# A state-space and mixture-of-experts layer: scatters without a chain, grouped small operations, and GpSimd's product in two halves

### Which function is being tuned?

```python
def _L0_attn_ref(x, ...):                      # x is 4 x 1024 x 256
    h = x * rsqrt(mean(x * x) + EPS) * norm_scale
    xs, res = split(h @ w_in, 2)               # 512 channels each
    res = silu(res)
    xs = silu(_causal_depthwise_conv(xs, conv_w, conv_b))
    delta, B, C = split(xs @ w_xproj, [dt_rank, dt_rank + N])
    delta = softplus(delta @ w_dt + b_dt)
    deltaA = exp(delta[..., None] * A)         # N = 16 states for each channel
    deltaBx = (delta * xs)[..., None] * B[:, :, None, :]
    ys = scan(deltaA, deltaBx)                 # y[t] = a[t] * y[t-1] + b[t], along time
    y = einsum('blcn,bln->blc', ys, C)
    return x + ((y + xs * D) * res) @ w_out
def _L0_ffn_ref(hidden_states, ...):           # 8 experts, 2 for each of 4096 tokens
    normed = hidden_states * rsqrt(var + 1e-08) * norm_weight
    shared = maximum(normed @ sw1 + sb1, 0) @ sw2 + sb2
    probs = sigmoid(flat @ router_w.T)
    scores, idx = top_k(probs, 2)
    w = scores / (sum(scores) + 1e-06)
    # routed: sum over the two experts of w * (relu(flat @ ew1[e] + eb1[e]) @ ew2[e] + eb2[e])
    return shared + routed
x = layernorm(x + _L0_attn_ref(x, ...))
x = layernorm(x + _L0_ffn_ref(x, ...))
```

### What was edited?

The product with B of a step is issued as two instructions of 128x1024, each with a count of its own, and the scans of the first two tiles wait for the first count only. The waits that count products elsewhere count two for each step. VectorE's small operations for the normalization, the choice of experts and the rows stand in three groups behind tiles (8, 0), (11, 0) and (14, 0) of the step table, where before nearly each had a tile of its own. In the expert stage GpSimd no longer waits for the scatter before, each of con_dram's two parts has two spare rows in place of one, and rows of other experts go to a spare row that belongs to the block's parity. VectorE copies a block's four numbers (hold_meta) after adding the first bias of that block, and computes its row numbers and weights (meta) one turn later, just ahead of add_b2 of the same block.

```diff
@@ -88,7 +88,7 @@
     rows_dram = nc.dram_tensor("rows_dram", [ROWS, ROW], F32).ap()
 
 
-    CON = T + 1
+    CON = T + 2
     con_dram = nc.dram_tensor("con_dram", [TOPK * CON, O], F32).ap()
 
 
@@ -222,7 +222,8 @@
         hT = sb("hT", [P, 2, HC, P])
         eo = sb("eo", [P, 2, O])
         eb = sb("eb", [P, 2, O])
-        wt = sb("wt", [P, 2, 3])
+        mt = sb("mt", [P, 2, 4])
+        wt = sb("wt", [P, 2, 4])
         dest = sb("dest", [P, 2, 1], U32)
         eb2_s = sb("eb2_s", [P, E, O])
         zero = sb("zero", [P, ROW])
@@ -423,7 +424,7 @@
             nc.gpsimd.memset(ones[:], 1.0).then_inc(s_c2, 1)
             nc.gpsimd.iota(exp_no.rearrange("p (s e) -> p s e", s=NSUB), pattern=[[0, NSUB], [1, E]], base=0,
                            channel_multiplier=0, allow_small_or_imprecise_dtypes=True).then_inc(s_c2, 1)
-            nc.gpsimd.iota(tok[:], pattern=[[P, NSUB]], base=1, channel_multiplier=1,
+            nc.gpsimd.iota(tok[:], pattern=[[P, NSUB]], base=2, channel_multiplier=1,
                            allow_small_or_imprecise_dtypes=True).then_inc(s_c2, 1)
             nc.gpsimd.iota(base, pattern=[[REGION, E]], base=0, channel_multiplier=0,
                            allow_small_or_imprecise_dtypes=True).then_inc(s_c2, 1)
@@ -460,9 +461,11 @@
                     pool.wait_ge(b_here[f], 64 * (k + 1))
                 if Q >= NX:
                     pool.wait_ge(y_acc, summed(Q - NX))
-                nc.gpsimd.tensor_tensor(X[:, Q % NX], rep[:, g % 2, 1],
-                                        B4[:, f:f + 1, :].broadcast_to([P, NR, TC]),
-                                        ALU.mult).then_inc(bx_ready, 1)
+                for h in range(2):
+                    r = slice(h * (NR // 2), (h + 1) * (NR // 2))
+                    nc.gpsimd.tensor_tensor(X[:, Q % NX, r], rep[:, g % 2, 1, r],
+                                            B4[:, f:f + 1, :].broadcast_to([P, NR // 2, TC]),
+                                            ALU.mult).then_inc(bx_ready, 1)
 
             def scatter(k, part):
 
@@ -496,9 +499,8 @@
                     nc.gpsimd.memset(zero[:], 0.0).then_inc(s_base, 1)
 
 
-            def hand_out(i, par, turn):
-
-                after(pool, eo_out[1 - par], (turn + par) * 16)
+            def hand_out(i, par):
+
                 pool.wait_ge(eo_ready, i + 1)
                 settled(pool)
                 nc.gpsimd.indirect_dma_start(
@@ -507,12 +509,12 @@
 
             def one_pass(t):
                 for par in range(2):
-                    hand_out(t * 2 + par, par, t)
+                    hand_out(t * 2 + par, par)
 
             one_pass(0)
             with pool.Fori(1, NBLK // 2) as t:
                 one_pass(t)
-            hand_out(NBLK - 1, 0, NBLK // 2)
+            hand_out(NBLK - 1, 0)
 
 
             for k in range(NT):
@@ -542,7 +544,7 @@
 
             def load_b(k, f):
                 sp.wait_ge(bcw_done, 16 * (k + 1))
-                after(sp, bx_ready, (k - 1) * NQ + NQ - NF + f + 1)
+                after(sp, bx_ready, 2 * ((k - 1) * NQ + NQ - NF + f + 1))
                 for i in range(NG):
                     row = i * NF + f
                     sp.dma_start(B4[i * GJ:(i + 1) * GJ, f, :],
@@ -564,7 +566,7 @@
             def load_rep(k, c):
                 g = k * CH + c
                 sp.wait_ge(ud_out[c % 2], 16 * (g // 2 + 1))
-                after(sp, bx_ready, (g - 2) * NF + NF)
+                after(sp, bx_ready, 2 * ((g - 2) * NF + NF))
                 after(sp, dA_ready, ((g - 2) * NF + NF) * NR)
                 src = ud_dram[k % 2, c].rearrange("(r j) w t -> j w r t", j=GJ)
                 for i in range(NG):
@@ -694,7 +696,7 @@
             stage3_over(sp)
             for k in range(NT):
                 for j in range(TOPK):
-                    rows = con_dram[1 + j * CON + k * TC:1 + j * CON + (k + 1) * TC, :]
+                    rows = con_dram[2 + j * CON + k * TC:2 + j * CON + (k + 1) * TC, :]
                     sp.dma_start(con[:, k, j], rows.rearrange("(s p) d -> p s d", p=P)).then_inc(con_here[k], 16)
             for k in range(NT):
                 sp.wait_ge(fin_ready, k + 1)
@@ -1011,8 +1013,9 @@
 
             def scan(k, q, r):
                 Q = k * NQ + q
+                if r % (NR // 2) == 0:
+                    dve.wait_ge(bx_ready, 2 * Q + r // (NR // 2) + 1)
                 if r == 0:
-                    dve.wait_ge(bx_ready, Q + 1)
                     if k % HALVES:
                         dve.wait_ge(carry_done, (k // HALVES) * NQ * NR + (q + 1) * NR)
                 dve.wait_ge(dA_ready, Q * NR + r + 1)
@@ -1166,14 +1169,13 @@
                          (2, 2): [(residual, -1, 0)], (3, 0): [(residual, -1, 1)],
                          (3, 1): [(add_rows, -2, 1, 0)], (3, 2): [(add_rows, -2, 1, 1)],
                          (3, 3): [(stats, -1, 0), (stats, -1, 1)], (4, 0): [(stats, -1, 2)], (4, 1): [(stats, -1, 3)],
-                         (4, 2): [(moments, -1)], (4, 3): [(variances, -1)], (7, 3): [(inverses, -1)],
-                         (8, 0): [(biases, -1)], (10, 3): [(prob_one, -1)], (11, 0): [(prob_inverse, -1)],
-                         (11, 1): [(equal, -1)], (11, 2): [(greater, -1)], (11, 3): [(ties, -1)],
-                         (12, 0): [(beaten, -1)], (12, 1): [(ranks, -1)], (12, 2): [(chosen, -1)], (12, 3): [(tops, -1)],
-                         (13, 3): [(pick_all, -1)], (14, 0): [(sums, -1)],
-                         (14, 1): [(add_rows, -1, 0, 0), (slot_rows, -1)], (14, 2): [(add_rows, -1, 0, 1), (score_sum, -1)],
-                         (14, 3): [(score_eps, -1)], (15, 0): [(score_inverse, -1)], (15, 1): [(weights, -1)],
-                         (15, 2): [(experts, -1)]}
+                         (4, 2): [(moments, -1)], (4, 3): [(variances, -1)],
+                         (8, 0): [(inverses, -1), (biases, -1)],
+                         (11, 0): [(part, -1) for part in (prob_one, prob_inverse, equal, greater, ties, beaten, ranks,
+                                                           chosen, tops)],
+                         (14, 0): [(part, -1) for part in (pick_all, sums, slot_rows, score_sum, score_eps, score_inverse,
+                                                           weights, experts)],
+                         (14, 1): [(add_rows, -1, 0, 0)], (14, 2): [(add_rows, -1, 0, 1)]}
 
             def parts(k, at):
                 late = []
@@ -1244,43 +1246,53 @@
                                             bias.unsqueeze(2).broadcast_to([P, HC // 2, P]),
                                             ALU.add).then_inc(hb_ready, 1)
 
+            def hold_meta(i, par, turn):
+
+                dve.wait_ge(xb_here[par], turn * 16 + 16)
+                if not isinstance(i, int) or i >= 2:
+                    dve.wait_ge(m_link, i * 2 - 2)
+                nc.vector.tensor_copy(mt[:, par, :], xb[:, par, D:D + 4]).then_inc(meta_done, 1)
+
             def meta(i, par, turn):
 
                 e = dve.value_load(block_exp[0:1, ds(i, 1)], min_val=0, max_val=E - 1)
-                dve.wait_ge(xb_here[par], turn * 16 + 16)
+                dve.wait_ge(meta_done, i + 1)
                 after(dve, eo_out[par], turn * 16)
-                nc.vector.tensor_tensor(wt[:, par, 0:1], xb[:, par, D + 3:D + 4], exp_no[:, ds(e, 1)], ALU.not_equal)
-                nc.vector.tensor_tensor(wt[:, par, 1:2], xb[:, par, D + 1:D + 2], xb[:, par, D:D + 1],
-                                        ALU.subtract).then_inc(m_link, 1)
-                dve.wait_ge(m_link, i + 1)
+                nc.vector.tensor_tensor(wt[:, par, 0:1], mt[:, par, 3:4], exp_no[:, ds(e, 1)], ALU.not_equal)
+                nc.vector.tensor_tensor(wt[:, par, 1:2], mt[:, par, 1:2], mt[:, par, 0:1], ALU.subtract)
+                nc.vector.tensor_scalar(wt[:, par, 3:4], mt[:, par, 2:3], float(par), None, ALU.max).then_inc(m_link, 1)
+                dve.wait_ge(m_link, i * 2 + 1)
                 nc.vector.scalar_tensor_tensor(out=wt[:, par, 2:3], in0=wt[:, par, 0:1], scalar=wt[:, par, 1:2],
-                                               in1=xb[:, par, D:D + 1], op0=ALU.mult, op1=ALU.add)
+                                               in1=mt[:, par, 0:1], op0=ALU.mult, op1=ALU.add)
                 nc.vector.scalar_tensor_tensor(out=dest[:, par, :], in0=wt[:, par, 0:1], scalar=float(CON),
-                                               in1=xb[:, par, D + 2:D + 3], op0=ALU.mult,
-                                               op1=ALU.add).then_inc(meta_done, 1)
+                                               in1=wt[:, par, 3:4], op0=ALU.mult, op1=ALU.add).then_inc(m_link, 1)
 
             def add_b2(i, par, turn):
                 e = dve.value_load(block_exp[0:1, ds(i, 1)], min_val=0, max_val=E - 1)
                 dve.wait_ge(B_done, i + 1)
                 nc.vector.tensor_tensor(eb[:, par, :], psP[:, 1, 0:O], eb2_s[:, e, :], ALU.add).then_inc(eb_ready, 1)
 
-            meta(0, 0, 0)
```

(11 more changed lines are left out.)

### Where does the old version spend its time?

The page is one execution under the profiler, slowest core; times in us unless marked ns, Lnnn a source line. Parts: engine busy times, 40 slices in busy tenths (PEclk is TensorE's granted clock), DMA queues, the critical chain, the costliest instruction groups (busy, mean ns, idle before and its releaser), DMA issues. The chain is left out here.

```text
span 1988.4 us, 24368 instructions
## 1 busy us (share of the span) xinstructions
PE 1591.9 (80%) x6945; PEld 988.9 (50%) x6946; DVE 1301.1 (65%) x2057; ACT 945.8 (48%) x1795; POOL 895.9 (45%) x416
## 2 busy tenths in 40 slices
PE   4286687888897888877888858869999999999980
PEld 2021223534533534524525414758877888887770
DVE  3088999899899899999899999222222222222226
ACT  2477665567565567665576543212222222222223
POOL 0385876586585586686586672111011111011114
PEclk9699897797897797997897878879999999999995
DMA  4552643353353353353353340764444444444437
GB/s 131 123 153 50 153 117 86 91 133 86 91 133 82 95 131 72 106 132 87 80 133 86 99 113 6 236 201 144 156 158 158 150 149 154 156 157 158 158 111 256
DMA packets 136951, 252.14 MB, mean 127 GB/s; under 512 B 15313, under 2 KB 68418, under 8 KB 136754
## 3 DMA queue, kind: packets, MB, share of 16 engines
q1 hardware_dynamic: 130402, 233.49, 42.3%
q0 software_dynamic: 6480, 17.83, 2.4%
HBM read 205.76 MB, written 45.51 MB: 126 GB/s over the span
## 5 line engine op out<-in xcount | busy, mean ns | idle before, releaser
L463 POOL TENSOR_TENSOR big<-big,B 128x2048 f32<-128x2048 f32 x128 | 579.8, 4535 | 223.4 <-PE psA L1453 187.8
L880 ACT ACTIVATE psH<-big,A_q 128x512 f32<-128x512 f32 x512 | 352.4, 691 | 210.1 <-DVE big L1029 200.5
L1020 DVE TENSOR_TENSOR_SCAN psH<-psH,big 128x512 f32<-128x512 f32 x256 | 311.3, 1217 | 80.4 <-POOL big L463 42.5
L1029 DVE TENSOR_TENSOR big<-psH,C 128x512 f32<-128x512 f32 x512 | 342.6, 669 | 0.0
L1020 DVE TENSOR_TENSOR_SCAN psH<-psH,carry,big 128x512 f32<-128x512 f32 x256 | 326.3, 1274 | 17.6 <-ACT psH L880 17.5
L504 POOL DMA_INDIRECT con_dram<-eo,dest x71 | 67.9, 956 | 565.8 <-ACT eo L932 556.7
L1453 PE MATMUL psA<-big,gsum 128*32 128x512 f32 x1024 | 243.5, 698 | 70.1 <-DVE big L1029 69.6
L1521 PE MATMUL psP<-big,hT 128*128 x1136 | 266.3, 388 | 35.5 <-issue 33.6
L1510 PE MATMUL psH<-nTb,ew_s 128*128 128x128 f32 x2272 | 272.4, 279 | 1.1 <-DMA ew_s<-in_L_ffn_ew_dram 0.2
L1510 PEld LDWEIGHTS psH<-nTb,ew_s 128*128 128x128 f32 x2272 | 262.2, 193 | 19.5 <-issue 18.4
L1521 PEld LDWEIGHTS psP<-big,hT 128*128 128x128 f32 x1136 | 212.0, 192 | 77.9 <-issue 51.4
(11 more groups left out here) (164 smaller groups left out, 1667.0 us busy)
## 6 DMA issues: line engine op xcount, KB each, us to landing
ew_s<-in_L_ffn_ew_dram SPq DMA_DIRECT2D x71, 1024.0 KB, 5.1
big<-ud_dram SPq DMA_DIRECT2D x128, 512.0 KB, 8.3
ud_dram<-ud SPq DMA_DIRECT2D x32, 512.0 KB, 2.7
xb<-rows_dram SPq DMA_DIRECT2D x71, 130.0 KB
B<-bc_dram SPq DMA_DIRECT2D x128, 64.0 KB, 2.3
C<-bc_dram SPq DMA_DIRECT2D x128, 64.0 KB, 2.2
big<-in_L_ffn_ew_dram SPq DMA_DIRECT2D x8, 1024.0 KB
big<-con_dram SPq DMA_DIRECT2D x16, 512.0 KB, 8.8
```

The source lines that it names most:

```text
L463: nc.gpsimd.tensor_tensor(X[:, Q % NX], rep[:, g % 2, 1], B4[:, f:f + 1, :].broadcast_to([P, NR, TC]), ALU.mult).then_inc(bx_ready, 1)
L880: nc.scalar.activation(psH[:, r, :], rep[:, g % 2, 0, r, :], ACT.Exp, scale=A_q[:, c, r, f:f + 1]).then_inc(dA_ready, 1)
L1020: nc.vector.tensor_tensor_scan(psH[:, r, :], psH[:, r, :], X[:, Q % NX, r, :], start, ALU.mult, ALU.add).then_inc(scan_done, 1)
L1029: nc.vector.tensor_tensor(X[:, Q % NX, r, :], psH[:, r, :], C4[:, f, :], ALU.mult).then_inc(hc_ready, 1)
```

### How long did it take before?

| What | Value |
|---|---|
| Time, median of 3 runs | 1965.81 us (1964.98 to 1972.96) |
| The profiled execution's own time | 1990.18 us |
| Its span | 1988.4 us |
| VectorE (DVE) busy over the span | 1301.1 us, 2057 instructions |
| GpSimd (POOL) busy over the span | 895.9 us, 416 instructions |
| TensorE (PE) busy over the span | 1591.9 us |
| ScalarE (ACT) busy over the span | 945.8 us |
| GpSimd's products with B | 128, mean 4535 ns |
| From 700 to 1200 us (scan stage): DVE, POOL, PE, ACT busy | 473.9, 353.4, 405.0, 311.3 us |
| From 1500 to 1700 us (expert stage): DVE, POOL, PE, ACT busy | 55.1, 23.0, 184.7, 54.8 us |
| DVE's wait for the scatter (L1252, 68 times) | 280.7 us |
| DVE from 300 to 1200 us, waits at L1124, L1081, L1070 | 10.1, 3.7, 5.4 us |
| Landing of scatters in the chain that ended last | 18% of the span |

### Did it help?

New time over old: 0.9416, so faster.

The changed kernel takes 1854.97 us (median of 4 runs, 1851.38 to 1857.09) against 1969.38 us for the kernel before in the same comparison. The ratio is 0.9416, with a 95% interval of 0.9382 to 0.9449: 114 us less. The forecast was 1893 us, in a range of 1848 to 1935 us.

A forecast was written before the change was run, and what follows sets the result against it. VectorE was taken to bound the scan stage and TensorE's turn nearly the expert stage. Savings of 64, 25, 2 and 7 us sum to 98 us; less 25 us for waiting taken over, that gives 1893 us, range 1848 to 1935 us.

The forecast's parts named there:

- TensorE's own turn is nearly as long: Expert stage: TensorE's busy times and 0.52 us issue make 8.50 us of an 8.57 us block; removing the loop gives 7 us.
- the loop through the landing of a scatter: Expert stage: scatter landing, four small operations, bias, weighing, next scatter; removing it gives about 0.1 us a block over 71 blocks.
- 64 us for shorter and rarer holds of small operations behind GpSimd's instruction: Scan stage: halves and grouped small operations save 8 us of 16 us holding in each of 8 turns.
- 25 us for waits on ScalarE: Scan stage: groups come later than results they read, so waits of 10.1, 3.7 and 5.4 us in six turns vanish.
- 2 us at the start: Scan stage: starting the scan after the first product may gain 2 us.
- 25 us taken off: Deducted from the 98 us sum because ScalarE, TensorE and GpSimd take over part of the waiting.
- the 16 us of holding a turn: Scan stage: of about 20 us a turn in VectorE's small operations, 4 us estimated as work, 16 us as holding.
- The eighth turn: Scan stage: savings counted over 8 turns, from small operations and waits seen in six turns.
- the forecast saw the change end slower, about 2000 us: Scan stage: about eleven small operations each held a full 2.27 us, 25 us a turn; chance of slower 0.07.

### Why the time fell by more than forecast, and from another place

**The main cause is the expert stage, and there the place of VectorE's small operations.** A turn is the work for one block of 128 rows. In the kernel before, VectorE computed a block's row numbers and weights one turn ahead, between the first bias of that block and the second bias of the block before. Those operations had to wait until the scatter of two blocks earlier had landed, because it read the row numbers that they overwrite, and the second bias queued behind them, and behind it the weighing and the next scatter. So each turn held one full landing: 5.3 to 5.6 us of DMA and about 3 us of small operations, bias, weighing and issue, 8.38 us on average. The change copies a block's four numbers early and computes one turn later, where the awaited scatter has long landed. The turn is TensorE's 7.25 us (3.57, 0.22 and 3.46 us in the chain of work that ended last), and from the first to the last of the 71 scatters it takes 504.1 us instead of 586.6 us. With these operations alone put back in their old place, one turn ahead and without the copy, the changed kernel took 1935.5 us, against 1855.0 us as changed: 80.6 of the 114 us. The new expert stage alone, with the scan stage as before, brought the kernel to 1883.8 us from 1975.2 us, 91 us.

**The step that failed: "TensorE's own turn is nearly as long", so the loop was worth only 0.1 us a block, 7 us.** The forecast of 1893 us named the loop through the landing of a scatter, but it added TensorE's 3.83, 0.44 and 3.71 us of busy time and 0.52 us of issue to 8.50 us and took that for TensorE's limit. It was not: the scatters before were 8.38 us apart on average, which is already less. The gap of 0.52 us followed a wait for the block's rows, whose load was itself held until the small operations were done; after the change, where TensorE does not stop there, the same register load of the expert's number behind it leaves no gap. With that load moved ahead of the transposes in the kernel before, the gap went and the time stayed (1973.6 us, ratio 0.999, 0.9965 to 1.0015), as a wait of 0.6 to 0.8 us came in ahead of the first layer. The recorded durations also overlap at their ends: the three of a turn add up to 7.73 us after the change (3.73, 0.38 and 3.62), in a turn of 7.25 us. The term was 7 us and measured 81 to 91 us.

**The landing of 5.5 us was part of the loop, and not fixed.** From its issue a scatter landed after 5.5 us at the median in the kernel before and in the two others with a turn of 8.4 to 8.5 us, and after 2.9 to 3.0 us in the changed kernel and the four others with a turn of 7.2 us. From 1500 to 1780 us the scatter starts together with the 1 MB load of expert weights in the kernels with the long turn (0.05 to 0.06 us apart at the median) and 2.25 to 2.5 us after it in those with the short one. The meeting of the two may be what slows the landing, but no run separates it. If a landing had taken 2.9 us in the old order, the loop would be about 6 us by an estimate (the same 3 us, and 2.9), shorter than TensorE's 7.25 us.

**"Scatters without a chain" gave nothing.** With GpSimd's wait for the scatter before put back into the changed kernel it took 1850.2 us. Scatters are 7.23 us apart there and land after 2.9 us, so that wait is over before it could hold anything up. With the wait left out but the small operations in their old place, the turn was 8.48 us on average, no shorter than before. The forecast hung its gain on removing the loop and did not say which of the edits removed it.

**The scan stage was over-sized.** There the change issues GpSimd's product with B in two halves and puts VectorE's small operations in three groups. The forecast gave it 64 us for shorter and rarer holds of small operations behind GpSimd's instruction, 25 us for waits on ScalarE and 2 us at the start, with 25 us taken off: 66 us. Measured from 1883.8 to 1855.0 us it gave 29 us (26 us by the ratios). That small operations are held until GpSimd's instruction ends was right. But the 16 us of holding a turn came from one execution of 1990 us, 20.8 us above the median of its kernel: over the whole span the small operations were 143 us busy there, and 131.5 and 127.5 us in two other traces with the same scan stage. They fell to 105.7 us, 22 us less than the last of these, where 64 us were forecast. The eighth turn, which the forecast counted too, had nothing to save: its choice of experts starts after 1270 us, and GpSimd's last product had started at 1213.7 us. The idle time ahead of the small operations fell by 12 us (43.5 to 31.1), not 25.

**The halves were thought to help, and with the groups they brought no gain.** With the product whole again and the groups kept the kernel took 1843.8 us (ratio 0.9361, against 0.9416 as changed, with intervals that meet); with the old places, halves took it from 1883.8 to 1865.8 us. An operation that stands alone is held for the rest of one GpSimd instruction, so a shorter one helps. In a group of dependent operations each waits for the one before; in that time GpSimd has gone from one half to the next, and the next operation is held again. In one group of the changed kernel four holds add up to 8.86 us, in the same group with the whole product two add up to 6.19 us. This is the way in which the forecast saw the change end slower, about 2000 us, with some eleven holds of a full half in each turn. It happened in part: over the span the small operations were 98 to 106 us busy with halves in three traces and 90.5 us with the whole product. The largest group escaped it, because GpSimd was idle there: in one turn it had nothing to run from 735.64 to 742.47 us, and that group's operations took 0.43 us or less each.

The time came inside the range only by luck, because the two misses were opposite: some 75 to 85 us too little in the expert stage and about 37 us too much in the scan stage.

### What carries over to other kernels?

When a loop through a DMA and an engine's own turn look equally long, don't take the sum of that engine's busy records and its "issue" gaps as its limit: a gap right behind a wait may be slack of the loop, and the start-to-start times of an undisturbed turn are the test. In an in-order queue, put an operation that waits for a buffer's release behind the work that the next release depends on, and copy out what it needs early. Small operations of VectorE that GpSimd can hold belong together where GpSimd is idle; here splitting GpSimd's instruction helped where they stood alone and multiplied the holds of a dependent group.

### What was not expected of the hardware?

In these traces a held operation let the next one through if that one had no wait of its own: behind the cast of 2.34 us the sum L1141 took 0.15 us although GpSimd's next half began at about the same time, and behind the product of 4.40 us with the whole product the copy L1155 took 0.16 us. Operations that first wait for the result before them (L1145, L1153) were held again, for 2.20 and 2.05 us. GpSimd's own durations showed no trace of the contest: 4494 to 4722 ns for the whole product before, and 2336 to 2388 ns for a half, so that two halves take 4.72 us against 4.53 us.

The same scatter of 128 rows took 5.5 us from issue to landing at the median in the kernels with a turn of 8.4 to 8.5 us and 2.9 us in the changed one, as told above.
